# A block with a selective scan and routed experts on one core: 15 expert tiles instead of 16, and normalisation and row work in other steps

**Profiler page.** How to read it: one execution, slowest core, us unless ns; L and a number is a source line. 1 busy time by engine, 2 the same in 40 slices (tenths; PEclk the granted TensorE clock), 3 DMA queues, 4 the chain that set the end, 5 groups by cost and what they waited for, 6 DMA issues and landing times.

```text
span 1252.5 us, 36511 instructions
## 1 busy us (share of the span) xinstructions
PE 1145.4 (91%) x13874; PEld 909.4 (73%) x13874; DVE 1017.5 (81%) x2537; ACT 819.2 (65%) x1654; POOL 786.7 (63%) x715
## 2 busy tenths in 40 slices
PE   2398888999999999999999999999999999999998
PEld 1266666878778786878778787877878687877876
DVE  4277889797988889898988989798898989787753
ACT  1674837776677768677676777667776867764432
POOL 3633366576686767767676767677676766646350
PEclk7599999999999999999999999999999999999999
DMA  4000003425143433524244342524444341524600
GB/s 127 18 2 11 2 19 105 117 79 157 51 149 111 129 116 106 154 56 156 79 136 120 119 128 77 162 56 137 115 134 119 102 147 39 175 69 136 192 20 18
DMA packets 135198, 123.48 MB, mean 99 GB/s; under 512 B 13936, under 2 KB 101488, under 8 KB 135024
## 3 DMA queue, kind: packets, MB, share of 16 engines
q1 hardware_dynamic: 126560, 105.78, 28.4%
q0 software_dynamic: 7168, 14.69, 4.0%
q10 hardware_dynamic: 1296, 0.68, 0.2%
HBM read 92.79 MB, written 28.31 MB: 97 GB/s over the span
## 4 chain that ended last, share of the span: by engine, by line
PE 76%; DVE 14%; issue 5%; ACT 3%; POOL 1%; DVEq 1%; SPq 0%; DMA 0%; POOLq 0%; ACTq 0%
PE scan_ps L1423 20%; PE scan_ps L1443 13%; PE work L1530 10%; PE y_ps L1462 8%; PE up_ps L1573 6%; PE work L1469 5%; DVE state L1048 4%; PE scan_ps L1632 3%; DVE scan_ps L1039 2%; ACT decay L771 2%; PE up_ps L1569 2%; DVE rt L1226 1%; PE work L1491 1%; PE scan_ps L1617 1%; PE up_ps L1617 1%
## 5 line engine op out<-in xcount | busy, mean ns | idle before, releaser
L771 ACT ACTIVATE decay<-dt,neg_a 128x256 f32<-128x256 f32 x1024 | 425.1, 497 | 1.1 <-DVE dt L1078 0.5
L1048 DVE TENSOR_SCALAR state<-scan_ps 128x512 f32<-128x512 f32 x512 | 328.8, 684 | 77.6 <-PE scan_ps L1443 75.3
L1039 DVE TENSOR_TENSOR scan_ps<-scan_ps,state 128x512 f32<-128x512 f32 x512 | 332.5, 694 | 62.9 <-PE scan_ps L1423 59.1
L1423 PE MATMUL scan_ps<-ident,decay 128*128 128x128 f32 x2048 | 300.1, 284 | 49.1 <-DVE state L1048 44.1
L1423 PEld LDWEIGHTS scan_ps<-ident,decay 128*128 128x128 f32 x2048 | 227.8, 143 | 103.8 <-DVE state L1048 66.3
L1443 PE MATMUL scan_ps<-dtx_tok,b_rows 32*128 32x128 f32 x4096 | 217.9, 297 | 9.1 <-DVE scan_ps L1039 9.1
L1443 PEld LDWEIGHTS scan_ps<-dtx_tok,b_rows 32*128 32x128 f32 x4096 | 166.4, 186 | 82.3 <-DVE scan_ps L1039 59.8
L1462 PE MATMUL y_ps<-state,c_diag 128*32 128x128 f32 x4096 | 164.9, 279 | 0.0
L592 POOL DMA_INDIRECT slots_in<-h,place x112 | 111.5, 996 | 69.5 <-issue 44.3
L534 POOL TENSOR_TENSOR b_rows<-b_tok,row_mask 128x1024 f32<-128x1024 f32 x64 | 120.9, 1912 | 17.8 <-PE scan_ps L1443 17.8
L544 POOL DMA_INDIRECT yg<-slots_out,place x112 | 108.3, 967 | 37.2 <-issue 30.9
(11 more groups left out here) (188 smaller groups left out, 1539.8 us busy)
## 6 DMA issues: line engine op xcount, KB each, us to landing
w_batch<-in_w_ffn SPq DMA_DIRECT2D x224, 256.0 KB
xg<-slots_in SPq DMA_DIRECT2D x56, 256.0 KB, 3.4
slots_out<-yo SPq DMA_DIRECT2D x56, 256.0 KB, 3.2
x_in<-in_x SPq DMA_DIRECT2D x64, 64.0 KB, 2.4
x_res<-in_x SPq DMA_DIRECT2D x64, 64.0 KB, 3.5
out_y<-base SPq DMA_DIRECT2D x64, 64.0 KB, 1.8
slots_in<-xg SPq DMA_DIRECT2D x4, 512.0 KB, 6.1
decay<-in_w_ffn SPq DMA_DIRECT2D x8, 256.0 KB, 4.3
```

Of the source, the lines that this page charges most:

```text
L771: nc.scalar.activation(decay[:, groups, n, :], dt[:, q % 2, tokens].rearrange("p (g b) -> p g b", b=BQ), ACT.Exp, scale=neg_a[:, n:n + 1]) ...
L1039: nc.vector.tensor_tensor(half_of(i), half_of(i), rows_of_state(k + 1, i), ALU.mult).then_inc(decayed, 1)
L1048: nc.vector.tensor_scalar(rows_of_state(k, i), half_of(i), -CLIP, CLIP, ALU.max, ALU.min).then_inc(state_done, 1)
L1423: last = nc.tensor.matmul(scan_ps[:, g // 2, g % 2 * D:(g % 2 + 1) * D], decay[:, at // BQ, :, :].rearrange("p n b -> p (n b)"), ident[:, ...
```

**Old kernel.**

| what | value |
|---|---|
| time, median of 3 runs | 1254.14 us (1253.75 to 1254.43) |
| the profiled execution's own time | 1254.28 us |
| span of the profile | 1252.5 us |
| mean granted clock of TensorE | 0.971 |
| busy: TensorE, VectorE, ScalarE, GpSimd | 91%, 81%, 65%, 63% |
| chain of waits that ended last: PE, DVE, issue, ACT, POOL | 76%, 14%, 5%, 3%, 1% |
| a full round (590.00 to 662.60 us): PE, DVE, ACT, POOL busy | 69.36, 62.99, 50.89, 51.29 us |
| PE idle ahead of the transposes of the decays, all rounds | 49.1 us, of it 44.1 for the clip |

**Task.**

```python
def layernorm(x): return (x - mean(x)) / sqrt(var(x) + 1e-5)

h = layernorm(x) * (1 + ca) + sa                 # x: (32, 256, 128)
x = x + ga * scan_block(h)
h = layernorm(x) * (1 + cb) + sb
x = x + gb * ffn(h)

def scan_block(h):                               # D = 128, N = 32
    xc, z = split(h @ in_proj_w.T + in_proj_b)
    xs = silu(conv(xc, conv_w) + conv_b)         # 4 taps over time
    B, C = xs @ B_w.T + B_b, xs @ C_w.T + C_b
    dt = clip(softplus(xs @ dt_w.T + dt_b), 0.001, 0.2)
    for t in range(256):                         # state: (32, D, N)
        state = clip(state * exp(dt[t] * A) + dt[t] * B[t] * xs[t], -10, 10)
        y[t] = sum over N of C[t] * state
    return layernorm((y * silu(z)) @ out_w.T + out_b + h) * ln_g + ln_beta

def ffn(h):                                      # 8 experts, F = 256
    top 2 of softmax(h @ Wg), shares normalised to sum 1
    return gelu(h @ W1) @ W2 + sum over the 2 of share * (gelu(h @ Wu[e]) @ Wd[e])
```

**Patch.** Three things are done together. The number of sorted tiles is taken from a bound: 1,024 copies over 8 experts never fill more than 15 tiles, so the fourth batch has three tiles, in loads, transposes, products, GELU and stores. VectorE's moments of x move from step 7 to step 10, its normalises of x from 9 to 11, those of the projection from 10 to 9. GpSimd's rows of B for the first half of the next chunk, two products in step 14, are now made one in step 10 and one in step 12; the root of x's variances moves from step 7 to 10, and the second four gathers from step 8 to 6, right behind the first four.

```diff
-SLOTS = BATCHES * PER * P
+TILES = (2 * TOK - E) // P + E
+SIZES = [min(PER, TILES - m * PER) for m in range(BATCHES)]
+SLOTS = TILES * P
...
+def weights_loaded(m, q):
+
+    return 16 * (sum(SIZES[m % 2::2]) * q + sum(SIZES[m % 2:m + 1:2]))
...
                 nc.gpsimd.tensor_tensor(rstd[:, :], ve[:, :], minus_half[:, 0:1].broadcast_to([P, n]),
                                         ALU.pow).then_inc(rstd_done, 1)
-            def b_half(half, q):
-
-                pool.wait_ge(b_kept, q + 1)
-                if not isinstance(q, int) or q >= 1:
-                    pool.wait_ge(added, HALVES * (T * (q - 1) + HT * (half + 1)))
-                for j in (2 * half, 2 * half + 1):
-                    last = nc.gpsimd.tensor_tensor(
-                        b_rows[:, j, :, :, :],
-                        b_tok[:, j, :].unsqueeze(1).unsqueeze(3).broadcast_to([P, ROWS // BQ, N, BQ]),
-                        row_mask[:, :].rearrange("p (a b) -> p a b", b=BQ).unsqueeze(2).broadcast_to([P, ROWS // BQ, N, BQ]),
-                        ALU.mult)
-                last.then_inc(rows_done[half], 1)
+            def b_tile(half, i, q):
+
+                if i == 0:
+                    pool.wait_ge(b_kept, q + 1)
+                    if q >= 1:
+                        pool.wait_ge(added, HALVES * (T * (q - 1) + HT * (half + 1)))
+                j = 2 * half + i
+                last = nc.gpsimd.tensor_tensor(
+                    b_rows[:, j, :, :, :],
+                    b_tok[:, j, :].unsqueeze(1).unsqueeze(3).broadcast_to([P, ROWS // BQ, N, BQ]),
+                    row_mask[:, :].rearrange("p (a b) -> p a b", b=BQ).unsqueeze(2).broadcast_to([P, ROWS // BQ, N, BQ]),
+                    ALU.mult)
+                if i == 1:
+                    last.then_inc(rows_done[half], 1)
             def gather(q, i):
...
                     if k == 0 and scan:
-                        b_half(1, c)
+                        b_tile(1, 0, c)
+                        b_tile(1, 1, c)
                     if k == 1 and prep:
...
                             pool.wait_ge(final_step, 2 * q)
                         gather(q, 0)
-                    if k == 7 and norm:
-                        inverse_root(mv1[:, :, 1], ve1, rstd1, NT + 1, mv1_done, ve1_done, rstd1_done, c + 2, NT + 1)
+                        gather(q, 1)
                     if k == 7 and post:
                         q = c - 1
                         inverse_root(mv2[:, :, 1], ve2, rstd2, NT, mv2_done, ve2_done, rstd2_done, q, NT)
-                    if k == 8 and moe:
-                        gather(c - 3, 1)
                     if k == 9 and ffn:
                         q = c - 2
...
+                    if k == 10 and norm:
+                        inverse_root(mv1[:, :, 1], ve1, rstd1, NT + 1, mv1_done, ve1_done, rstd1_done, c + 2, NT + 1)
+                    if k == 10 and prep:
+                        b_tile(0, 0, c + 1)
...
+                    if k == 12 and prep:
+                        b_tile(0, 1, c + 1)
...
-                    if k == 14 and prep:
-                        b_half(0, c + 1)
...
+                width = TOK if m == SHARED else SIZES[m] * P
...
-                    nc.scalar.activation(hid[:, n % HBUF, f, :], up_ps[f][:, :], ACT.Gelu).then_inc(gelu_done[f], 1)
+                    nc.scalar.activation(hid[:, n % HBUF, f, 0:width], up_ps[f][:, 0:width], ACT.Gelu).then_inc(gelu_done[f], 1)
...
-                    if k == 7 and norm and c > -2:
-                        dve.wait_ge(x_loaded, LOADS * (c + 3))
-                        moments(x_in, bn1, mv1, NT + 1, mv1_done)
...
                         nc.vector.sem_inc(work_read, 1)
-                    if k == 9 and norm and c > -2:
+                    if k == 9 and post:
+                        q = c - 1
+                        dve.wait_ge(rstd2_done, q + 1)
+                        normalise(o, o, mv2, rstd2, NT, on_done)
+                    if k == 10 and norm and c > -2:
+                        dve.wait_ge(x_loaded, LOADS * (c + 3))
+                        moments(x_in, bn1, mv1, NT + 1, mv1_done)
+                    if k == 11 and norm and c > -2:
                         q = c + 2
...
                         normalise(h, x_in, mv1, rstd1, NT + 1, xn_done)
-                    if k == 10 and post:
-                        q = c - 1
-                        dve.wait_ge(rstd2_done, q + 1)
-                        normalise(o, o, mv2, rstd2, NT, on_done)
                     if k == 12 and post:
...
-                sp.dma_start(slots_out[q % 2][m * PER * P:(m + 1) * PER * P, :].rearrange("(u p) d -> p u d", p=P),
-                             yo[:, m % 2, :, :]).then_inc(yo_stored[m % 2], 16)
+                sp.dma_start(slots_out[q % 2][m * PER * P:(m * PER + SIZES[m]) * P, :].rearrange("(u p) d -> p u d", p=P),
+                             yo[:, m % 2, 0:SIZES[m], :]).then_inc(yo_stored[m % 2], 16)
...
-                    last = turn(lambda j: xg[:, m % 2, j, :], range(PER))
+                    last = turn(lambda j: xg[:, m % 2, j, :], range(SIZES[m]))
...
-                    pe.wait_ge(w_loaded[m % 2], 16 * PER * (2 * q + m // 2 + 1))
+                    pe.wait_ge(w_loaded[m % 2], weights_loaded(m, q))
...
-                        for u in range(PER):
+                        for u in range(SIZES[m]):
```

More of the change, by code:

```diff
@@ L245, in adaln_block @@
         place = sb("place", [P, 2, TAKES * NT], U32)
[L246 to L249, removed]
+        beyond = sb("beyond", [P, TILES, E])
+        iota_s = sb("iota_s", [P, TILES, 1])
+        expert_f = sb("expert_f", [P, TILES])
+        expert = sb("expert", [P, 2, TILES], U32)
         shares = sb("shares", [P, 2, TAKES, NT])
@@ L398, in _ @@
             for dst in slots_in:
-                for half in range(2):
-                    sp.dma_start(dst[half * SLOTS // 2:(half + 1) * SLOTS // 2, :].rearrange("(u p) d -> p u d", p=P),
-                                 xg[:, :, :, :].rearrange("p s u d -> p (s u) d")).then_inc(zeroed, 16)
+                for m in range(0, TILES, 2 * PER):
+                    n = min(2 * PER, TILES - m)
+                    sp.dma_start(dst[m * P:(m + n) * P, :].rearrange("(u p) d -> p u d", p=P),
+                                 xg[:, :, :, :].rearrange("p s u d -> p (s u) d")[:, 0:n, :]).then_inc(zeroed, 16)
             def find_experts(q, m):
                 return [sp.value_load(expert[0:1, q % 2, s:s + 1], min_val=0, max_val=E - 1)
-                        for s in range(m * PER, (m + 1) * PER)]
+                        for s in range(m * PER, m * PER + SIZES[m])]
             def load_weights(m, q, experts):
@@ L424, in load_slots @@
                     sp.wait_ge(work_full, work_count(f"turnx{m - 2}", q + 2))
-                sp.dma_start(xg[:, m % 2, :, :],
-                             slots_in[q % 2][m * PER * P:(m + 1) * PER * P, :].rearrange("(u p) d -> p u d", p=P))\
+                sp.dma_start(xg[:, m % 2, 0:SIZES[m], :],
+                             slots_in[q % 2][m * PER * P:(m * PER + SIZES[m]) * P, :].rearrange("(u p) d -> p u d", p=P))\
                   .then_inc(xg_loaded[m % 2], 16)
@@ L495, in adaln_block @@
         CONSTS = 3 + 1 + 3
-        CLIPPED = 3 + 1 + 5 + E + 2 + E * PER + BATCHES * PER + 1
+        CLIPPED = 3 + 1 + 5 + E + 2 + E * PER + TILES + 1
         @block.gpsimd
@@ L789, in keep_slots @@
                     act.wait_ge(up_done[FT - 1], n)
-                nc.scalar.activation(xg_t[:, :], work[:, :], ACT.Copy).then_inc(work_read, 1)
+                nc.scalar.activation(xg_t[:, 0:SIZES[m] * P], work[:, 0:SIZES[m] * P], ACT.Copy).then_inc(work_read, 1)
             def keep_down(m, c):
@@ L797, in keep_down @@
                     act.wait_ge(yo_stored[m % 2], 16 * n)
-                nc.scalar.activation(yo[:, m % 2, :, :].rearrange("p u d -> p (u d)"), work[:, :],
+                nc.scalar.activation(yo[:, m % 2, 0:SIZES[m], :].rearrange("p u d -> p (u d)"), work[:, 0:SIZES[m] * D],
                                      ACT.Copy).then_inc(work_read, 1)
@@ L957, in _ @@
                     nc.vector.memset(limits[:, e, 0:e, i:i + 1], float(i * P)).then_inc(set_up, 1)
-            for i in range(BATCHES * PER):
+            for i in range(TILES):
                 nc.vector.memset(iota_s[:, i, :], float(i)).then_inc(set_up, 1)
-            n += E * PER + BATCHES * PER + 1
+            n += E * PER + TILES + 1
             def moments(src, bn, mv, tiles, mv_done):
@@ L1269, in find_experts @@
                 n = 2 * q
-                nc.vector.tensor_tensor(beyond[:, :, :], ends[:, 1:E + 1].unsqueeze(1).broadcast_to([P, BATCHES * PER, E]),
-                                        iota_s[:, :, :].broadcast_to([P, BATCHES * PER, E]), ALU.is_le).then_inc(expert_step, 1)
+                nc.vector.tensor_tensor(beyond[:, :, :], ends[:, 1:E + 1].unsqueeze(1).broadcast_to([P, TILES, E]),
```

(5 more changed lines are left out.)

**Forecast.** TensorE was taken as the bound, busy 69.4 of 72.6 us a round. Gains of 2.0, 1.2 and 0.9 less 1.0 leave 3.1 us in some 12 rounds, 37 us plus a little: 1254 less 40 is 1214 us (1200 to 1236).

**Outcome.**

| | before | changed |
|---|---|---|
| time, median (lowest to highest) | 1254.29 us (1253.75 to 1256.41) | 1244.89 us (1244.29 to 1246.83) |
| span of the profile | 1252.5 us | 1242.6 us |
| mean granted clock of TensorE | 0.971 | 0.988 |
| chain of waits: PE, POOL, DVE, issue | 76%, 1%, 14%, 5% | 54%, 18%, 13%, 10% |

The account below looks back on a forecast made before the run.

Parts of the forecast that it names:

- I take off 1.0 us: Steps 6 to 11: eight gathers ahead of the second root, row product beside normalises; up to 1.9 us, about half swallowed.
- The strongest way to the other side: Steps 9 to 12: GpSimd becomes late; 4 us a round eats everything, 0.4 more gives 1260 us; slower had chance 0.04.
- Moments out of step 7: Step 7: TensorE idles 1.51 us and its transposes last 1.94 for 1.25; moving the moments to step 10 saves 2.0 us a round.
- Rows of B out of step 14: Step 14: GpSimd's long products hold up VectorE's 128x4 operation, 1.39 us; moving the rows saves 1.2 us a round.
- The row product beside the normalises of x in step 11: Step 11: first row product starts with the normalises (1.36 us), holding them up; within up to 1.9 us, slack swallowing half.
- One tile less: One up and one down product plus transpose shrink about 1.1 us; most counts since TensorE is the bound: 0.9 us.

**Why the prediction was wrong.**

**The main cause of the measured outcome.** The change took VectorE's and GpSimd's late work out of steps 7 and 14, which shortens these two by 1.25 and 2.00 us in a round of 71.15 us. But it also put eight indirect gathers in one row ahead of the root of the projection's variances, and moved the normalise that needs this root from step 10 to step 9. GpSimd needs 22.7 us from its first scatter to that root (8 scatters, an add, 8 gathers at about 1.27 us each, the root), whatever VectorE saves in steps 4 to 9. So the normalise waited 1.85 us and was then held up by GpSimd's next add (2.08 us for 1.11); step 9 grew from 4.65 to 6.56 us and TensorE idled 1.70 us, in 4 of 11 full rounds with a slower clock in the next step. With the second four gathers alone put back into their old step, the kernel took 1227.97 us instead of 1244.89: the row took back 17 us of a gain of 26. Whether the normalise left in step 10, behind all eight gathers, would have done as well was not run.

**The forecast itself, 1214 us (1200 to 1236), against 1244.89.** It added up 2.0 us a round for the moments, 1.2 for the rows of B and 0.9 for the tile, took off 1.0, and counted 3.1 us in each of 12 full rounds; a round at full clock became 1.28 us shorter. The direction was right, the size four times too large. The step that failed is the term against it, "I take off 1.0 us": the row of eight gathers was named there but got no price of its own, and the 1.0 us was worked out for step 11. In its place the runs showed 1.9 us a round at full clock in step 9, none in step 11, and slower clock behind; undoing that row alone brings the time to 1227.97 us, inside the range. The times to see it were in the trace of the kernel before, where GpSimd's first scatter and that root stand as follows:

```profile
626.26 1.07 POOL L592 DMA_INDIRECT slots_in<-h,place  x1 [2.11 <-DVE place L1265]
...
645.94 1.01 POOL L525 TENSOR_TENSOR rstd<-ve,minus_half 128x4 f32<-128x4 f32 x1
```

The root was ready 20.7 us behind the first scatter, with only four gathers ahead of it. In the changed kernel the normalise, a step earlier and behind a shorter step 7, could have started 20.9 us behind it (497.74 and 476.85 us), and four more gathers take 5 us. The strongest way to the other side named this very chain ("GpSimd, in strict order, becomes the late one in steps 9 to 12", roots behind the gathers). It cost 1.9 us in step 9 at full clock, not the 4 us that it was priced at, and had far too little weight in the range.

**Moments out of step 7, forecast 2.0 us a round.** The mechanism was right, the size too high. Step 7 fell by 1.25 us, 4.82 to 3.57. TensorE's idle time there went from 1.51 to 0.26 us, which is all of it. The rest of the 2.0 came from eight transposes of 1.94 us. They were read in a round where TensorE had just fallen to 1.2 GHz (granted clock 0.50); behind the same idle time at full clock they take 1.16 us, as in these rows of the kernel before, the timeline and the window of that slow stretch:

```profile
570.54 1.16 PE L1423 MATMUL scan_ps<-ident,decay 128*128 128x128 f32 x8 [1.51 <-DVE state L1048]
```

```profile
641.70:644.90 3.20, 3.20 (x15) 3.20 (x16) 2.37 (x7) 0.16 (x1) 2.37 (x3) 0.50 0.96 360
```

Such a stretch stood in 5 of 11 full rounds, so it was no loss of every round. In the changed kernel even the 1.25 us brought nothing: with the moments put back into step 7 alone it took 1244.84 us, the same time, as the wait in step 9 shrank. With the gathers out of the way the same move was worth 18.9 us (1246.87 to 1227.97): 1.25 us at full clock in each of 14 rounds, 17.5 us, and the rest is slower clock in three full rounds and a thinner one.

**Rows of B out of step 14, forecast 1.2 us a round.** The mechanism was right and the size a little low. Step 14 fell from 6.40 to 4.40 us, but with 16 tiles put back it takes 4.95, so 1.45 us of the 2.0 are the rows' own and 0.55 the tile's. A 128x4 operation that took 1.39 us beside a row product takes 0.16 us without it. This step is what the measured gain is mostly made of, since it lies outside GpSimd's row.

**The row product beside the normalises of x in step 11, forecast as the cost.** In the changed kernel it doesn't occur in the rounds at full clock, as the late step 9 pushes the normalises clear of it (step 11: 4.49 us). It came with the gathers put back: 2.96 us for 1.36, step 11 at 5.92 us. With the rows of B put back into step 14 step 11 was at 4.49 us again. So it was a real cost of 1.4 us, hidden behind the larger one.

**One tile less, forecast 0.9 us a round.** Wrong as argued. "Most of it counts, since TensorE is the bound" took an engine's busy share for the path. With the tile alone taken away TensorE had 1.0 us less work in a round, and the kernel took 1255.28 us, no less than before. The shorter down product of step 2 ran into GpSimd's convolution in step 3 (2: 4.74 for 5.09, 3: 5.01 for 4.66); the shorter up product lay beside VectorE's late work of step 14. Only together with the row move does the second part count: with 16 tiles put back into the changed kernel it took 1252.13 us, 0.6% more by the ratios, and 0.64 us more a round.

**The sum.** A round at full clock went from 71.15 to 69.87 us: steps 2, 7 and 14 give 3.5 us, steps 3 and 9 take 2.25. Over the 11 full rounds of the traces that is 14 us. The 11 rounds together took 789.6 us before and 778.9 us after, a gain of 10.7 us. Most of the difference is the clock: rounds with a slower stretch add 6.8 us to 11 times 71.15 before (5 rounds) and 9.1 us to 11 times 69.87 after (4 rounds); late steps 3 and 13 in other rounds add 0.2 and 1.2. A single round of 74.3 us carries 4.4 of these: GpSimd paused 2.09 us between two gathers where 0.30 is usual, and with no slack in its row all of it arrived, with a slower clock behind it (step 9: 8.46 us, step 10: 6.83 us at a clock of 0.65). The pause is not the change's: every one of the eight kernels' profiles has one of 1.3 to 2.3 us between two gathers at 700 to 715 us. With the second gathers put back it was 2.28 us and made that round 0.9 us longer.

**What to carry to other kernels.**

Before work is moved toward an engine's earlier steps, add up that engine's program order from the event that starts it to the result that another engine waits for, and set it against the time at which the result will be needed after the change, not before it. Savings between these two points don't add: the slowest row between them decides, so removing one late spot moves the wait to the next. An engine that is busy 90% of the time can still have all its saved work turn into idle time, if each step's end is set by another engine; ask for each shortened piece which step it lies in and what ends that step. And look at the granted clock beside a length before it goes into a sum: a stretch at half the clock makes TensorE's operations longer without being a cost of the wait in every round.

**What the runs showed of the hardware.**

- Some operations of VectorE between SBUF tiles stretch beside a long GpSimd operation and end behind it: 0.16 us became 1.39 (128x4 beside a row product), 1.36 became 2.96, 1.11 became 2.08, 0.49 became 0.84. The batch-norm statistics did not: four of them took 0.86 us at 663.48 us of the kernel before, beside GpSimd's 1.27 us product at 662.67, and 0.86 us beside none. Nor did operations that read PSUM, such as the clips (1.28 to 1.29 us for two in any place). Beside indirect DMAs the normalises kept 0.34 us each in the median, with single ones up to 0.53. The Trainium skill, page "SBUF — State Buffer", section "Who interferes with whom", says that VectorE and GpSimd share a port pair; that `tensor_scalar` can run in a two-port mode that takes this pair for the whole instruction, so that the later of the two waits; and that a VectorE operation with two SBUF inputs contends with a GpSimd one that reads SBUF. The traces agree: of the four rows that stretched three are `tensor_scalar` and the fourth has two SBUF inputs, and each ended behind GpSimd's operation. Which mode an operation ran in no trace shows.
- TensorE's clock fell from 2.4 to 1.2 GHz (granted clock 0.50) for part of the next steps behind idle times of 1.5 us and more in the full rounds, at about 1.3 to 1.6 us each in the kernel before and the changed one; the next step then mostly has a granted clock of 0.73 to 0.83. With the second gathers put back, TensorE idled 1.2 us once a round, and none of its full rounds had such a stretch, not even one with 1.78 us idle; with the rows of B in step 14 besides (1.74 us idle) 10 of 11 had it, and the kernel before (1.51 us idle) 5 of 11. With the moments put back alone none of 11 had it, behind 1.51 us in each and 2.17 us in one; and in a thinner early round it fell behind 1.06 us. So an idle time can cost about twice its length, but its length alone does not decide it; what does was not tested.
- An indirect DMA of 128 rows takes GpSimd about 0.96 us and 0.30 us between two, so eight in a row are 10 us in which nothing else of GpSimd runs.
